# Turning the experts' sums in two row groups of 64, into two banks and half a turn later

**Profiler page.** The page is one execution under the profiler, slowest core; times in us unless marked ns, Lnnn a source line. Parts: engine busy times, 40 slices in busy tenths (PEclk is TensorE's granted clock), DMA queues, the critical chain, the costliest instruction groups (busy, mean ns, idle before and its releaser), DMA issues.

```text
span 195.2 us, 3664 instructions
## 1 busy us (share of the span) xinstructions
PE 175.6 (90%) x1252; PEld 99.9 (51%) x1252; DVE 130.8 (67%) x392; ACT 118.8 (61%) x236; POOL 60.6 (31%) x81
## 2 busy tenths in 40 slices
PE   6989899799886999899999967999979999699994
PEld 6545278358854555546556335535634445244444
DVE  4299797585687563968576993567497966944660
ACT  0478657343587698587767656166597469476540
POOL 4000003105109930353035306230693552345220
PEclk9999999999999999999999997579999999999999
DMA  4316139200000000000000004902920159039401
GB/s 115 77 29 139 19 39 241 27 3 0 2 3 0 0 0 3 2 2 3 0 3 0 2 8 117 202 0 64 219 43 0 42 135 189 0 90 212 100 16 26
DMA packets 17042, 10.60 MB, mean 54 GB/s; under 512 B 11394, under 2 KB 16642, under 8 KB 17024
## 3 DMA queue, kind: packets, MB, share of 16 engines
q1 hardware_dynamic: 16416, 10.31, 25.3%
q10 hardware_dynamic: 608, 0.06, 0.2%
HBM read 9.51 MB, written 0.86 MB: 53 GB/s over the span
## 4 chain that ended last, share of the span: by engine, by line
PE 66%; DVE 20%; issue 6%; ACT 5%; POOL 1%; DVEq 0%; POOLq 0%; ACTq 0%
PE ps L1336 9%; PE ps L1261 8%; PE ps L1344 7%; PE ps L1233 6%; PE ps L1065 5%; PE ps L1247 4%; DVE ts L681 4%; PE ps L1295 3%; PE ps L1030 3%; PE ps L1117 3%; PE ps L1120 2%; PE ps L1176 2%; PE ps L1199 2%; DVE n L734 2%; DVE st L567 2%
## 5 line engine op out<-in xcount | busy, mean ns | idle before, releaser
L1008 ACT ACTIVATE ts<-ps,b1s 128x378 f32<-128x378 f32 x64 | 32.0, 577 | 13.5 <-PE ps L1336 13.5
L681 DVE CUSTOM_DVE_ANT_0 ts<-ps,hankel 126x742 f32<-126x742 f32 x24 | 22.3, 930 | 16.8 <-PE ps L1233 16.8
L952 ACT ACTIVATE xT<-ts,nmax 126x742 f32<-126x742 f32 x24 | 21.9, 912 | 12.1 <-DVE nmax L681 12.0
L1336 PE MATMUL ps<-nS,w1s 64*128 64x378 f32 x128 | 27.1, 527 | 1.0 <-ACT ts L1008 1.0
L1344 PE MATMUL ps<-ts,w2s 128*64 128x378 f32 x128 | 24.1, 494 | 0.1
L961 ACT ACTIVATE pT<-ps 126x384 f32<-126x384 f32 (+1 forms) x48 | 20.5, 480 | 3.9 <-PE ps L1247 3.3
L1261 PE MATMUL ps<-pT,vals 126*64 126x378 f32 x96 | 19.9, 525 | 2.0 <-DVE vals L622 1.1
L1233 PE MATMUL ps<-kS,qk 64*126 64x372 f32 x96 | 21.0, 504 | 0.5 <-DVE qk L641 0.5
L382 POOL TENSOR_TENSOR ln<-ln,half_neg 126x6 f32<-126x6 f32 (+1 forms) x3 | 5.5, 1846 | 49.2 <-DVE ln L579 49.2
L1247 PEld LDWEIGHTS ps<-ident,xT 62*126 62x126 f32 (+1 forms) x288 | 11.8, 141 | 13.1 <-issue 6.6
L1336 PEld LDWEIGHTS ps<-nS,w1s 64*128 64x128 f32 x128 | 12.2, 194 | 11.7 <-ACT ts L1008 4.6
(11 more groups left out here) (174 smaller groups left out, 307.7 us busy)
## 6 DMA issues: line engine op xcount, KB each, us to landing
gb<-gate_rows SPq DMA_DIRECT2D x8, 378.0 KB, 6.1
qk<-gate_rows SPq DMA_DIRECT2D x8, 378.0 KB, 6.5
xT<-in_x_columns SPq DMA_DIRECT2D x2, 375.0 KB, 3.4
hankel<-table_ext SPq DMA_DIRECT2D x1, 675.3 KB
xr<-in_x SPq DMA_DIRECT2D x4, 157.5 KB
w1s<-in_L_ffn_W SPq DMA_DIRECT2D x2, 256.0 KB
out<-h SPq DMA_DIRECT2D x3, 157.5 KB
w2s<-in_L_ffn_W SPq DMA_DIRECT2D x1, 256.0 KB
```

Source lines behind the costliest of these rows:

```text
L681: nc.vector.tensor_tensor_reduce(out=sc[:, i % 2, :].rearrange("p (h m) -> p h m", h=2), in0=s, in1=bias, scale=-1.0, scalar=BIG, op0=ALU. ...
L952: nc.scalar.activation(pr[:, i % 2, 0:NW], sc[:, i % 2, :], ACT.Exp, bias=nmax[:, i % 2:i % 2 + 1], scale=-1.0, accum_out=rsum[:, i:i + 1] ...
L1008: nc.scalar.activation(ge[:, k % RG, :], ps[:, k % 4, 0:HALF], ACT.Gelu, bias=b1s[:, k % E:k % E + 1]).then_inc(gelu_done, 1)
L1336: mm(ps[:, k % 4, 0:HALF], w1s[rows, e, :], nS[rows, b, HALF * hf:HALF * hf + HALF], start=True, stop=True).then_inc(up_mm, 1)
```

**Timings so far.**

- median of 3 runs: 198.23 us (195.83 to 198.49)
- profiled execution, its own time: 196.99 us
- its span in the profile: 195.2 us
- mean granted TensorE clock: 0.972
- PE busy: 175.6 us (90%)
- DVE busy: 130.8 us (67%)
- ACT busy: 118.8 us (61%)
- POOL busy: 60.6 us (31%)
- one add of `y_down`, L831 / L833, mean: 349 / 358 ns
- one gating, L816, mean: 607 to 610 ns

**Task.**

```python
logits = xf @ gate_w + gate_b
probs = softmax(logits)
cw = top-2 of probs, other experts 0          # N x 8
for each of 8 experts:                        # D = 64, H = 128
    h = gelu(xf @ w1 + b1)
    y = h @ w2 + b2
    out += cw[:, e:e+1] * y
result = h1 + out
```

**Change tried.**

`y_rows(n)` moves from behind the second products of step 8(n+1)+7 to behind the first product of step 8(n+2)+3, ahead of that step's `post` and second products. Each of the three transposes becomes two, one for each 64 partitions: the even experts into bank 6, the odd ones into bank 5, which `down` also uses. So `y_rows` also waits until the gating has read bank 5 (`yg_done` at 4n+6), and every fourth `down` (k % 4 == 2, the next that writes bank 5) waits until DVE has read the odd half (`y_odd`). On DVE `y_down(n)` adds the odd half first and moves from step 8(n+2)+1, behind `gated`, to step 8(n+2)+3, ahead of it.

```diff
@@ VectorE
-                y = ps[0:P, 6, 0:3 * 128].rearrange("p (t s c) -> p s t c", s=2, c=C)
-                nc.vector.tensor_tensor(yo[:, b, tiles, :], y[:, 0, :, :], h1[:, b, tiles, :], ALU.add).then_inc(y_even, 1)
-                dve.wait_ge(y_even, n + 1)
-                nc.vector.tensor_tensor(yo[:, b, tiles, :], y[:, 1, :, :], yo[:, b, tiles, :], ALU.add).then_inc(y_sum, 1)
-
-            for k in range(KC + LAG + 3):
+                even, odd = (ps[0:P, bank, 0:3 * C].rearrange("p (t c) -> p t c", c=C) for bank in (6, 5))
+                nc.vector.tensor_tensor(yo[:, b, tiles, :], odd, h1[:, b, tiles, :], ALU.add).then_inc(y_odd, 1)
+                dve.wait_ge(y_odd, n + 1)
+                nc.vector.tensor_tensor(yo[:, b, tiles, :], even, yo[:, b, tiles, :], ALU.add).then_inc(y_sum, 1)
+
+            for k in range(KC + LAG):
...
                 for b, part in DVE_POST.get(S0 + k, ()):
                     post(b, part)
+                if k % E == 3 and k > 2 * E:
+                    y_down(k // E - 2)
                 if LAG <= k < KC + LAG and (k - LAG) % 2 == 0:
                     gated((k - LAG) // 2)
-                if k % E == 1 and k > 2 * E:
-                    y_down(k // E - 2)
+            y_down(LAST)
@@ TensorE
                 if k % 2 == 0:
                     at_least(pe, yg_done, k // 2 - 1)
+                if k % 4 == 2:
+                    at_least(pe, y_odd, turned[0])
                 side = C * (k % 2)
...
+            turned = [0]
+
             def y_rows(n):
 
                 pe.wait_ge(y_acc, n + 1)
                 at_least(pe, y_sum, n)
+                pe.wait_ge(yg_done, QE * n + 6)
                 for t in range(3):
-                    ins = tp(ps[0:P, 6, 128 * t:128 * t + 128], yg[n % 2][:, 0, P * t:P * t + P], ident[:, :])
+                    for h, bank in ((0, 6), (1, 5)):
+                        rows = slice(C * h, C * h + C)
+                        ins = tp(ps[0:P, bank, C * t:C * t + C], yg[n % 2][rows, 0, P * t:P * t + P],
+                                 ident[rows, rows])
                 ins.then_inc(yT_mm, 1)
+                turned[0] += 1
...
+                if k % E == 3 and k > 2 * E:
+                    y_rows(k // E - 2)
                 for b, step in PE_POST.get(S0 + k, ()):
                     post(b, step)
                 if k >= LAG and (k - LAG) % TURN == 0 and k < KC + LAG:
                     for m in range(k - LAG, k - LAG + TURN):
                         down(m)
-                if k % E == E - 1 and E < k < KC:
-                    y_rows(k // E - 1)
```

More of the change, by code:

```diff
@@ L203, in audio_tower @@
             sem("up_mm"), sem("gelu_done"), sem("down_mm"), sem("yg_done"), sem("yg_chain"), sem("y_acc"))
-        yT_mm, y_even, y_sum = sem("yT_mm"), sem("y_even"), sem("y_sum")
+        yT_mm, y_odd, y_sum = sem("yT_mm"), sem("y_odd"), sem("y_sum")
         fold_set, y_last = sem("fold_set"), sem("y_last")
```

**Effect.** The kernel now needs 1.3% more time.

The changed kernel takes 200.24 us (median of 6 runs, 199.36 to 200.68) beside 197.99 us for the kernel before (6 runs, 195.83 to 198.49). The ratio is 1.0127 with a 95% interval of 1.0073 to 1.0182: about 2.3 us slower. The profiled execution took 200.68 us, with a span of 198.8 us beside 195.2.

The account below looks back on a forecast made before the run. It took the kernel, where the change acts, as bound by TensorE, in places waiting on VectorE. Terms -0.6 + 1.3 + 0.7 + 0.5 = +1.9 us on 198.23 gave 200.1, shaded to 199.9 us for partly hidden stalls; range 197.0 to 202.3.

Parts of the forecast that it names:

- the three places of the loss: Step 27's third second product (1.3 us), the last batch's softmax chain (0.7 us) and the last turn at the end (0.5 us).
- the sum of +1.9 us: Whole kernel: -0.6 us gained, +1.3, +0.7 and +0.5 us lost, added to 198.23 us.
- At step 27 the third second product waits for VectorE, 1.3 us lost: TensorE wants it at 154.7 us; VectorE reads bank 5's odd half only by 155.9, after six normalizing operations: 1.3 us lost.
- or from about 153.5 once the two adds ahead of them are gone: Step 27 on VectorE: the six normalizing operations, 2.08 us, would start at about 153.5 instead of 154.18 us.
- Two adds move into the softmax's chain, 0.7 us lost: Last batch's VectorE softmax chain, 162.56 to 169.15 us: two adds of 0.35 us move in, 0.7 us lost.
- The last turn waits for the gating, 0.5 us lost: Kernel's end: the turn, begun at 187.72, must wait for gating ending 188.41; 0.7 us less a shorter turn's return, 0.5 lost.
- A turn of six by row groups costs 0.33 instead of 0.48 us: TensorE's turns: six transposes at 0.051 us each take about 0.33 us, where a turn of three costs 0.48 us.
- the number predicted for the gains: 0.6 us gained from cheaper turns, including 0.2 us for the removed wait on GpSimd's gather.
- The strongest way to the other side: VectorE reaches each odd half during the first pair of second products; stalls vanish, only gains count: 196.9 us.

**Why the prediction was right, and which of its terms were not.**

The main cause: the new order makes TensorE wait for VectorE. In the profiled stage the order alone costs 3.0 us (1.95 in the stretch with step 27, 0.71 in the softmax's chain, 0.34 in the last stretch, net of the cheaper turns). The last figure is from two traces of the changed order in which the clock stayed up there: both take 23.63 us, beside 23.29 before. When VectorE's adds were put ahead of the rest of their step, the six normalizing writes behind them, the last turn put back, and TensorE kept busy in two waits by products that nobody reads, the kernel took 195.97 us, where the kernel before with such filling took 195.82 us. Six of the seven turns shared bank 5 in the repaired kernel too, so it is the place of the reads and not the sharing that costs. The changed kernel with the filling, but with VectorE's order and the last turn left as they were, took 201.20 us; 1.16 us of its traced stage are a fall of the clock behind the waits for VectorE.

- *Predicted 199.9 us, range 197.0 to 202.3; measured 200.24 us.* The direction and the three places of the loss were right. That the size came so near is in part luck: the sum of +1.9 us stands beside 3.0 us of order in the traces and left out the clock, and the timed +2.25 us mixes both in a proportion that no run isolates. Two steps in the sum are slightly off by its own figures: six times 0.051 us are 0.31, not 0.33, and 155.9 less 154.7 is 1.2, not 1.3.
- *At step 27 the third second product waits for VectorE, 1.3 us lost.* The mechanism held, the size was off: 1.88 us of idle. The failed step is "or from about 153.5 once the two adds ahead of them are gone". The six writes did not move up: the prediction had them begin 0.33 us ahead of the step's second products, and they began 0.23 us behind them. They also need a factor that GpSimd computes (L442), which ends at 153.25 us in the changed trace; the writes start at 153.34 after 0.72 us of idle. With the writes put behind the adds, TensorE's idle at this place was gone. Before, the two adds (153.37 to 154.11 us) had filled the wait for GpSimd, as this line of the kernel before shows, whose end at 154.08 is followed by the writes at 154.18:

```profile
153.88 0.20 POOL L442 TENSOR_TENSOR ln<-ln 126x6 f32<-126x6 f32 x1
```

- *Two adds move into the softmax's chain, 0.7 us lost.* Right: that stretch grew from 8.07 to 8.78 us, and with the adds ahead of the softmax's parts it was 8.12 us. In the same step TensorE also stands idle 0.81 us at bank 5; the chain of waits does not pass through it, since VectorE's softmax ends later than TensorE's work of this stretch.
- *The last turn waits for the gating, 0.5 us lost.* Somewhat more: an idle of 0.83 us, and a last stretch 0.76 us shorter in the trace with that one turn put back; the timed runs of that kernel (199.77 us, ratio 1.0132) do not show it.
- *A turn of six by row groups costs 0.33 instead of 0.48 us.* It costs 0.18 us where the work is dense, so the gain of one turn is 0.30 us, twice what I took. The busy time per transpose in the attention stage, 0.051 us, was a bad measure: the groups there are short, and each counts in full the 0.22 us of its last transpose, most of which the next work hides where it is dense. By their starts the row groups' transposes come in pairs 0.061 us apart there, which makes 0.18 us for six. The Trainium skill, on the page "TensorE: Matmul & The Clock Gate", section "Part 3: Packing small matmuls — row/col tiling", says that products on different row groups of the array run at the same time; this trace agrees: in the turn at 179.96 us the two transposes of each pair, one for each row group, start within 0.01 us of each other and the pairs 0.06 us apart, and six half transposes take 0.18 us beside three whole ones in 0.48. With the waits repaired and the clock at 1.00, the stage takes 52.80 us beside 53.40 for the kernel before with its filling. That is 0.6 us less in all, the number predicted for the gains, but here net of all that the repaired order still changes, with a gain per turn that was predicted at half its size.
- *Not predicted: the granted clock.* In the changed kernel's trace TensorE ran at 0.65 of its clock from 170.8 to 175.7 us, behind a wait of 2.00 us; 1.63 us of that execution's last stretch are lost by it (25.26 us beside 23.63 with the clock up). Moving the first turn from step 15 to step 19 also leaves TensorE idle for 1.52 instead of 1.05 us at step 19, and in four of the seven traced kernels of the changed order with this idle unfilled the clock fell there.

The strongest way to the other side, that VectorE would reach each odd half in time, held at five of the seven turns (steps 19, 43, 51, 59 and 67 show no wait ahead of the third second product), not at step 27, where the normalizing writes stand ahead in its queue, and not at step 35, where the work of the gates does.

What stays open: how much of the timed 2.25 us is the clock. The order accounts for 3.0 us, more than the whole. Between the two profiled spans the 3.6 us are 3.0 of order and 1.63 of the clock in the stage, less the 1.01 us ahead of the stage, where TensorE ran at 0.50 of its clock from 119.4 to 129.4 us in the kernel before and only from 120.4 to 127.0 us in the changed one. The timed runs each carry a mixture of their own. Keeping TensorE busy in two waits of the kernel before gave a ratio of 0.9977 with an interval that includes no change, and in the changed kernel it left the falls behind the waits at bank 5, so no run isolates what the clock costs either of them.

**What to carry to other kernels.**

A buffer shared to make one operation cheaper ties its owner to the reader's whole queue: ask what the reader has ahead of the read at each of the places, and put the read first there. Before assuming that removed work lets the next operation start sooner, look for a second thing that it waits for. And small work that stands in a wait is free there, and costs when it is moved out; on TensorE the emptied wait was also followed by a fall of the granted clock in some executions here, which the timed runs then mix into the comparison.

**What the runs showed of the hardware.**

In the experts' stage the granted clock fell behind short waits, and not in each execution alike. Of the traces with an unfilled idle of about 1.52 us at step 19, four show a fall behind it (clock 0.54 to 0.66 over the next 4 to 8 us) and three none. Ahead of the last gates an unfilled idle of 2.00 to 2.13 us was followed by a fall in four traces and not in two. In the changed kernel's trace with both filled, a wait of 1.88 us and, 9 us later, one of 0.81 us were followed by a fall too. With both filled, the repaired kernel and the kernel before kept 1.00 from 135 to 191 us. While the clock is low, four first products take 2.4 to 2.9 us instead of 1.54 (their lengths in the timeline). The Trainium skill, on the page "TensorE: Matmul & The Clock Gate", section "What's actually happening", says that the clock has only two levels, 2.4 and 1.2 GHz, and is set by how busy TensorE has been of late. The traces agree with the two levels: in the changed kernel's the mean of 0.65 from 170.8 to 175.7 us is a mixture, with 0.50 from 171.6 to 174.8 us and 1.00 behind 175 us.
